# New engine orders, packed queries, one copy of the value sums per half tile, and the second normalisation on ScalarE

### Which function is being tuned?

```python
p = patches(x)                                        # 128 images, 16 patches of 768 values
h = concat([p @ tok_W.T + tok_b + pos_emb, txt], 1)   # (128, 48, 256)
x = layernorm(h) @ W_qkv + b_qkv                      # 768 columns
x = x.reshape(B, 16, 48, 48); q, k, v = split(x, 3, axis=-1)    # 16 heads, 48 positions, 16 wide
attn = softmax(q @ k.T * scale + causal_mask)
h = h + (attn @ v).reshape(B, 48, 256) @ W_out + b_out
z = layernorm(h)                                      # followed by a layernorm with gamma and beta
gamma = max(abs(xn))                                  # one maximum over the whole tensor
h = h + clip(xn * 128 / gamma) @ ternary(weight) * (gamma * beta / 128)
```

### What does the change do?

The loops over t are replaced by written-out orders for each engine. Besides:

- Queries are packed two to a 32-bit word, as float16, so `qp` and `qT` have half the size and the transpositions of queries on VectorE have half the elements. Keys stay as they were.
- The value sums of half a tile leave PSUM in one ScalarE instruction with 768 elements per partition in place of two with 384. Scores, values and their copies take the matching order of heads.
- The output projection has two parts in place of three: the first two row groups fill one bank and have one residual addition of 512 columns, the third has one of 256.
- z2 is made on ScalarE as scale * h + bias in three instructions; VectorE makes the bias, -mean * rs, for all three row groups in one instruction of 3 elements per partition.
- The two transpositions of z2 of a tile and the copies behind them stand one iteration later than before (`pe_turn_norm(s - 2, ...)`), and behind the loop for the last tile.

Helpers that only hold statements moved out of the loops (`act_turned`, `act_exp`, `pool_less`, `dve_scores`, `dve_norm1`, `dve_low1`, `dve_turn_outputs`, `dve_reciprocals`, `dve_outputs`) are left out of the diff, as are the heads of the pipeline and the order of GpSimd, which is subtractions 0 to 3, `pool_low` 0, subtraction 4, `pool_low` 1, subtraction 5, `power2`, subtraction 6, `pool_low` 2, subtraction 7, `power1`, with `pool_bias` behind subtraction 0.

```diff
-        qp = [sb(f"qp{i}", [P, J, 32]) for i in range(2)]
+        qp = [sb(f"qp{i}", [P, J // 2, 32]) for i in range(2)]
-        qT = [sb(f"qT{i}", [P, 32 * S]) for i in range(2)]
+        qT = [sb(f"qT{i}", [P, 32 * S // 2]) for i in range(2)]
...
-        qT16, kT16 = [halves(t) for t in qT], [halves(t) for t in kT]
+        qT16, kT16 = [t[:].bitcast(F16) for t in qT], [halves(t) for t in kT]
...
         def pe_iteration(pe, s, par, prev, cur, nxt, emb):
-            for t in range(8):
...
-                pe_stages(pe, s, par, prev, nxt, emb, t, 3)
+
+            if emb:
+                pe_embed(pe, s + 2, par, 0)
+            if prev:
+                pe_values(pe, s - 1, 1 - par, 6)
+            if cur:
+                pe_scores(pe, s, par, 0, None, prev)
+            if prev:
+                pe_turn(pe, s - 1, 1 - par, 7)
+            if s >= 2:
+                pe_turn_norm(pe, s - 2, 0)
+            if emb:
+                pe_embed(pe, s + 2, par, 1)
+            if cur:
+                pe_scores(pe, s, par, 1, 0, prev)
+                pe_scores(pe, s, par, 1, 1, prev)
+            if nxt:
+                pe_norm(pe, s + 1, 1 - par, 0, emb)
+                pe_norm(pe, s + 1, 1 - par, 1, emb)
+            if prev:
+                pe_values(pe, s - 1, 1 - par, 7)
+            if cur:
+                pe_turn(pe, s, par, 0)
+            if s >= 2:
+                pe_turn_norm(pe, s - 2, 1)
+            if cur:
+                pe_scores(pe, s, par, 2, 0, prev)
+                pe_scores(pe, s, par, 2, 1, prev)
+            if nxt:
+                pe_project(pe, s + 1, 1 - par, 0, 0)
+                pe_project(pe, s + 1, 1 - par, 0, 1)
+            if cur:
+                pe_values(pe, s, par, 0)
+                pe_scores(pe, s, par, 3, 0, prev)
+            if nxt:
+                pe_project(pe, s + 1, 1 - par, 1, 0)
+            if cur:
+                pe_turn(pe, s, par, 1)
+                pe_scores(pe, s, par, 3, 1, prev)
+            if prev:
+                pe_turn_outputs(pe, s - 1, 0)
+            if nxt:
+                pe_project(pe, s + 1, 1 - par, 1, 1)
+            if prev:
+                pe_turn_outputs(pe, s - 1, 1)
+            if cur:
+                pe_scores(pe, s, par, 4, 0, prev)
+                pe_scores(pe, s, par, 4, 1, prev)
+                pe_values(pe, s, par, 1)
+                pe_turn(pe, s, par, 2)
+            if s == 0:
+                pe.wait_ge(s_abs, 1)
+                pe_rows(pe, "mean")
+            if prev:
+                pe_project_out(pe, s - 1, 0)
+            if nxt:
+                pe_project(pe, s + 1, 1 - par, 2, 0)
+            if cur:
+                pe_turn(pe, s, par, 3)
+            if prev:
+                pe_project_out(pe, s - 1, 1)
+            if cur:
+                pe_values(pe, s, par, 2)
+                pe_scores(pe, s, par, 5, 0, prev)
+                pe_scores(pe, s, par, 5, 1, prev)
+                pe_values(pe, s, par, 3)
+                pe_scores(pe, s, par, 6, 0, prev)
+            if nxt:
+                pe_project(pe, s + 1, 1 - par, 2, 1)
+            if cur:
+                pe_turn(pe, s, par, 4)
+                pe_scores(pe, s, par, 6, 1, prev)
+            if nxt:
+                pe_turn_values(pe, s + 1, 1 - par, 0)
+            if cur:
+                pe_turn(pe, s, par, 5)
+            if nxt:
+                pe_turn_values(pe, s + 1, 1 - par, 1)
+            if cur:
+                pe_scores(pe, s, par, 7, 0, prev)
+                pe_scores(pe, s, par, 7, 1, prev)
+                pe_values(pe, s, par, 4)
+                pe_values(pe, s, par, 5)
+            if s == 0:
+                pe_columns(pe, "mean")
+            if cur:
+                pe_turn(pe, s, par, 6)
...
+        def pe_end(pe):
+
+            pe_turn_norm(pe, ST - 1, 0)
+            pe_turn_norm(pe, ST - 1, 1)
...
-                    g = 16 * hh + 2 * slot + v
+                    g = 16 * hh + 8 * (slot % 2) + 2 * (slot // 2) + v
                     for low in range(2):
                         mm = nc.tensor.matmul(psS[t % 2][64 * v:64 * v + S, slot, 0:S],
-                                              qT16[par][32 * c:32 * c + 32, g * S:(g + 1) * S, 1],
+                                              qT16[par][32 * c:32 * c + 32, g * S:(g + 1) * S],
...
-        EMBED = [(0, -1), (0, 1)]
-        NORM = (1, 1)
-        PROJECT = [(1, 3), (2, 1), (2, 2), (3, 0), (4, 1), (5, 1)]
-        VALUES = [(6, 1), (6, 3)]
-        OUTPUTS = [(2, 3), (3, 1)]
-        PROJECT_OUT = [(3, 3), (4, 2), (5, 0)]
-        NORM2 = [(7, 1), (7, 3)]
...
-        def pe_project_out(pe, s, r):
-            if r == 0:
+        def pe_project_out(pe, s, part):
+            if part == 0:
                 pe.wait_ge(c_ev, after(s, 2, 2))
                 if s == 0:
                     pe.wait_ge(w_o, 16 * 2)
             elif not last(s):
-                pe.wait_ge(w_ev, after(s, 3, r))
-            for k in range(KT):
-                mm = nc.tensor.matmul(C_bank(s, 2 + r)[:, 0:E], saT[:, k, r * P:(r + 1) * P], wo_sb[:, k, :],
-                                      start=(k == 0), stop=(k == KT - 1))
+                pe.wait_ge(w_ev, after(s, 2, 1))
+            for r in (0, 1) if part == 0 else (2,):
+                for k in range(KT):
+                    mm = nc.tensor.matmul(C_bank(s, 2 + part)[:, (r % 2) * E:(r % 2 + 1) * E],
+                                          saT[:, k, r * P:(r + 1) * P], wo_sb[:, k, :],
+                                          start=(k == 0), stop=(k == KT - 1))
             mm.then_inc(w_mm, 1)
 
         def pe_turn_norm(pe, s, k):
...
-                pe.wait_ge(w_ev, after(s, 3, 3))
+                pe.wait_ge(w_ev, after(s, 2, 2))
...
         def act_iteration(act, s, par, prev, cur, nxt, emb):
+            if prev:
+                act_turned(act, s - 1, 1 - par, 7)
+            if s >= 2:
+                act_norm2(act, s - 2, 0)
+            if cur:
+                act_exp(act, s, 0)
+            if nxt:
+                act_norm1(act, s + 1, 1 - par, 0)
+                act_norm1(act, s + 1, 1 - par, 1)
+            if prev:
+                act_half(act, s - 1, 1 - par, 7)
+            if cur:
+                act_turned(act, s, par, 0)
+                act_exp(act, s, 1)
+            if s >= 2:
+                act_norm2(act, s - 2, 1)
+            if cur:
+                act_turned(act, s, par, 1)
+            if prev:
+                act_outputs(act, s - 1, 0)
+                act_outputs(act, s - 1, 1)
+            if cur:
...
+            if cur:
+                act_turned(act, s, par, 5)
+                act_exp(act, s, 6)
+            if nxt:
+                act_values(act, s + 1, 1 - par, 1)
+            if cur:
+                act_turned(act, s, par, 6)
+                act_exp(act, s, 7)
+            if prev:
+                act_scale2(act, s - 1)
...
-            nc.scalar.activation(qp16[:, :, 0:D, 1], rows[:, :, 0:D], ACT.Copy).then_inc(qk_hi, 1)
+            nc.scalar.activation(qp16[:, :, 0:D, :], rows[:, :, 0:D].rearrange("p (i h) c -> p i c h", h=2),
+                                 ACT.Copy).then_inc(qk_hi, 1)
...
-            for hu in range(2):
-                dst = OT[:, :, 16 * hh:16 * hh + 16].rearrange("p s (k u v) -> p u k v s", u=2, v=2)[:, hu]
-                src = psO[hu][:, 0:8 * S].rearrange("p (k v s) -> p k v s", k=4, v=2)
-                a = nc.scalar.activation(dst, src, ACT.Copy)
-            a.then_inc(o_ev, 1)
+            dst = OT[:, :, 16 * hh:16 * hh + 16].rearrange("p s (u w) -> p u w s", u=2)
+            turned_o = pairs[1][:, :, 0:8 * S].rearrange("p u (w s) -> p u w s", s=S)
+            nc.scalar.activation(dst, turned_o, ACT.Copy).then_inc(o_ev, 1)
...
+        def act_scale2(act, s):
+
+            act.wait_ge(b2, after(s, 1, 1))
+            if not (s == 0):
+                act.wait_ge(t_mm, after(s - 1, 2, 2))
+            for r in range(R):
+                nc.scalar.activation(z2[:, r, :].unsqueeze(1), H[:, s:s + 1, r * E:(r + 1) * E], ACT.Identity,
+                                     bias=nb2[:, r:r + 1], scale=rs2[:, r:r + 1]).then_inc(zz2, 1)
+
...
-            nc.gpsimd.tensor_tensor(qp16[:, :, D:2 * D, 1], rows[:, :, 0:D], qp16[:, :, 0:D, 1],
-                                    ALU.subtract).then_inc(qk_lo, 1)
+            nc.gpsimd.tensor_tensor(qp16[:, :, D:2 * D, :], rows[:, :, 0:D].rearrange("p (i h) c -> p i c h", h=2),
+                                    qp16[:, :, 0:D, :], ALU.subtract).then_inc(qk_lo, 1)
...
         def dve_iteration(dve, s, par, prev, cur, nxt, emb):
+            if nxt:
+                dve_norm1(dve, s + 1)
+            if cur:
+                dve_scores(dve, s, 0, prev)
+            if emb:
+                dve_embed(dve, s + 2, par)
+            if cur:
+                dve_scores(dve, s, 1, prev)
+            if nxt:
+                dve_low1(dve, s + 1, 1 - par, 0)
```

(243 more changed lines are left out.)

196 lines of the change are left out of this document (45 added, 151 removed).

### What does the profiler show before the change?

How to read it: one execution, slowest core, us unless ns; L and a number is a source line. 1 busy time by engine, 2 the same in 40 slices (tenths; PEclk the granted TensorE clock), 3 DMA queues, 4 the chain that set the end, 5 groups by cost and what they waited for, 6 DMA issues and landing times.

```text
span 679.7 us, 23853 instructions
## 1 busy us (share of the span) xinstructions
PE 585.8 (86%) x10406; PEld 436.8 (64%) x10406; DVE 526.4 (77%) x984; ACT 318.0 (47%) x653; POOL 276.9 (41%) x313
## 2 busy tenths in 40 slices
PE   4479889899998989899899898998989899786497
PEld 3246667676666666667667676766676666665376
DVE  4666778887879796988787888879787978652697
ACT  0234636464555454545546374556564545532121
POOL 0145454545445362635263545444453635320000
PEclk9679999999899999999898999899989979876699
DMA  7301010101010101010100001010000000000044
GB/s 235 89 1 49 11 40 9 43 3 49 2 49 2 49 3 48 3 49 3 48 2 20 32 7 45 2 49 2 25 4 10 2 3 3 3 2 1 0 185 186
DMA packets 11848, 23.29 MB, mean 34 GB/s; under 512 B 2144, under 2 KB 5856, under 8 KB 11744
## 3 DMA queue, kind: packets, MB, share of 16 engines
q1 hardware_dynamic: 11744, 21.77, 9.7%
HBM read 13.37 MB, written 6.29 MB: 29 GB/s over the span
## 4 chain that ended last, share of the span: by engine, by line
PE 41%; DVE 35%; issue 11%; POOL 7%; ACT 3%; DMA 1%; SPq 1%; DVEq 0%; POOLq 0%; ACTq 0%
PE psA L377 6%; PE psA L352 6%; PE psO L312 6%; DVE Sm L590 5%; PE psS L283 5%; DVE qT L709 4%; PE psPC L296 4%; DVE O L618 4%; DVE z L662 4%; DVE kT L709 4%; DVE qkv L699 3%; POOL kp L563 3%; DVE mx L594 3%; PE psPC L417 3%; DVE st L714 3%
## 5 line engine op out<-in xcount | busy, mean ns | idle before, releaser
L538 POOL TENSOR_TENSOR Pr<-Sm,mx 128x384 f32<-128x384 f32 x128 | 109.7, 857 | 259.5 <-DVE mx L594 258.7
L453 ACT ACTIVATE PT<-psPC 128x384 f32<-128x384 f32 x128 | 64.4, 503 | 187.4 <-PE psPC L296 187.0
L590 DVE SCALAR_TENSOR_TENSOR Sm<-psS,small,mask 128x384 f32<-128x384 f32 x128 | 76.3, 596 | 83.2 <-PE psS L283 83.2
L377 PE MATMUL psA<-wq,hT 128*128 128x384 f16 x576 | 112.8, 335 | 19.2 <-DVE qkv L699 16.2
L312 PE MATMUL psO<-PT,vT 48*17 48x48 f32 x4096 | 114.4, 208 | 2.6 <-ACT PT L453 2.5
L312 PEld LDWEIGHTS psO<-PT,vT 48*17 48x17 f32 x4096 | 94.9, 96 | 33.1 <-issue 26.7
L283 PEld LDWEIGHTS psS<-kT,qT 32*48 32x48 f16 x4096 | 65.6, 97 | 42.5 <-issue 39.3
L296 PE MATMUL psPC<-ident,Pr 128*128 128x128 f32 x512 | 87.3, 296 | 0.0
L377 PEld LDWEIGHTS psA<-wq,hT 128*128 128x128 f16 x576 | 50.2, 100 | 54.9 <-DVE qkv L699 18.3
L283 PE MATMUL psS<-kT,qT 32*48 32x48 f16 x4096 | 82.1, 181 | 2.1 <-DVE kT L709 2.1
L594 DVE TENSOR_REDUCE mx<-Sm 128x8 f32<-128x384 f32 x128 | 70.8, 553 | 4.4
(11 more groups left out here) (102 smaller groups left out, 762.0 us busy)
## 6 DMA issues: line engine op xcount, KB each, us to landing
xp<-x_patches SPq DMA_DIRECT2D x16, 384.0 KB, 4.0
out<-H SPq DMA_DIRECT2D x16, 384.0 KB, 2.3
H<-txt_whole SPq DMA_DIRECT2D x16, 240.0 KB
H<-emb SPq DMA_DIRECT2D x32, 40.0 KB
tw_sb<-tok_w SPq DMA_DIRECT2D x1, 768.0 KB, 5.0
O<-w_qkv SPq DMA_DIRECT2D x1, 768.0 KB, 6.9
H<-emb SPq DMA_DIRECT2D x16, 48.0 KB
bq_sb<-b_qkv SPq DMA_DIRECT2D x1, 384.0 KB, 8.0
```

Source lines behind the costliest of these rows:

```text
L377: mm = nc.tensor.matmul(A_bank(par, 3 + 2 * r + ch)[:, 0:384], hT16[:, hw, k, r * P:(r + 1) * P], wq16[:, ww, k, ch * 384:(ch + 1) * 384], ...
L538: nc.gpsimd.tensor_tensor(Pr[t % 2][:, :, 0:S], Sm[t % 2][:], mx[t % 2][:].unsqueeze(2).to_broadcast([P, SLOTS, S]), ALU.subtract).then_in ...
L590: nc.vector.scalar_tensor_tensor(Sm[t % 2][:], psS[t % 2][:, :, 0:S], unscale, mask[:].unsqueeze(1).to_broadcast([P, SLOTS, S]), ALU.mult, ...
```

### How fast was the old version?

| quantity | value |
| --- | --- |
| time, median of 3 runs | 679.46 us (677.69 to 679.52) |
| the profiled execution | 681.56 us, span 679.7 us |
| TensorE matmul busy | 585.8 us, 86% |
| VectorE busy | 526.4 us, 77% |
| ScalarE busy | 318.0 us, 47% |
| GpSimd busy | 276.9 us, 41% |
| mean granted TensorE clock | 0.93 of full speed |
| chain that ended last | PE 41%, DVE 35%, issue 11%, POOL 7%, ACT 3% |

### Did it help?

Run time went down by 12.4%.

The changed kernel took 594.75 us (594.43 to 597.31) against 679.49 us before; the ratio is 0.876, with a 95% interval of 0.873 to 0.880. The prediction was 652 us, with a range down to 634 us.

A forecast was written before the change was run, and what follows sets the result against it. The prediction took the tile loop as bound by TensorE, VectorE close behind. Waits won, 16.2 (z2) + 7.6 (residual) + 8 (projection) = 32 us, less 5 us for new waits, gave 679.5 - 27 = 652 us, range 634 to 673 us.

The forecast's parts named there:

- The rival: All engines: the gain comes from about 3 us per tile taken from VectorE; new instructions in old orders 630 us or less.
- the limit named first: Tile loop: bound by TensorE, matmuls busy 31.45 of 34.5 us, with VectorE close behind at 27.96 us.
- the size of what could be won: Tile loop: matmul work stays the same, leaving roughly 3 us per tile of TensorE idle time, and the granted clock.
- The named waits: TensorE over 15 periods: 16.2 us for projection evacuation, 16.2 us for z2, 7.6 us for a residual addition, 40.0 in all.
- TensorE's waits for z2: TensorE over 15 periods: transposing z2 an iteration later should remove the whole wait, 16.2 us.
- The relief of VectorE: VectorE: loses z2 instructions, 2.0 us per tile, and 1.6 of 3.2 us query transpositions; half the evacuation wait won, 8 us.
- The term for the residual additions: TensorE over 15 periods: with one of three projection parts gone, most of this wait goes; 7.6 us counted.
- The granted clock: Tile loop: 0.95 in the period of 34.5 us, named as something that can be won, with no term in the sum.
- The strongest way to the other side: In-order TensorE waits for exponentials: old waits replaced by equal ones, 0.5 us more per 16 tiles, 687 us; slower 0.11.

### Why was the prediction wrong?

The prediction forecast 652 us, a gain of 27 us; the gain was 84.7 us. The main cause of the outcome is the rewritten orders of the engines: with the new instructions held fixed they took the kernel from 661.08 to 594.75 us. With the two transpositions of the second normalisation an iteration later everywhere, the four combinations are:

| | instructions of before | new instructions | difference |
| --- | --- | --- | --- |
| old orders | 668.98 us | 661.08 us | -7.9 us |
| new orders | 627.11 us | 594.75 us | -32.4 us |
| difference | -41.9 us | -66.3 us | |

(The kernel with 627.11 us already has the output projection in two parts. The four were timed in three series, in which the kernel before took 677.69, 679.49 and 680.51 us, so about 3 us of a difference can lie in that.) The new orders alone bring 42 us, and 66 us with the new instructions; the new instructions alone 8 us, and 32 us with the new orders. Part of these differences is the granted clock. The periods at the full clock leave it out: 35.10 and 34.53 us in the old orders, 32.14 and 30.7 us in the new. So per tile the orders bring 3.0 and 3.8 us, the instructions 0.6 and 1.4 us. The rival, that the work taken from VectorE makes the gain, has fallen: with 27.09 us of VectorE work per tile the period is 34.53 us in the old orders, and with 26.89 us it is 30.7 us in the new.

**The direction was right, and so was the limit named first.** TensorE bounds the tile loop. In the kernel after it has a share of 67% in the chain that ended last, where it had 41%, and its matmuls are busy for 30.38 of 30.72 us.

**The step that failed was the size of what could be won.** The prediction took the 31.45 us of matmul busy time in a stretch of 34.5 us as work that stays, and so only the remaining 3 us per tile as what could be won; its range ended at 634 us, 45 us below the kernel before. In fact the 15 periods became 79.3 us shorter. Matmul idle time in them fell from 50.6 to 11.5 us, or by 39 us, and matmul busy time, which the prediction held fixed, from 482.8 to 442.5 us, or by 40 us. About 9 us of these are the clock in the first twelve periods. The rest of the 84 us lies almost all in the head of the pipeline, 4.5 us, which the prediction expected to stay as it was. It goes with the new orders too: the first period began at 80.2 to 80.9 us in every kernel that had most of them, and at 82.1 to 85.0 us in the others. The busy time fell with 640 matmuls in every case at the full clock:

| kernel | period | matmul busy | weight loads busy |
| --- | --- | --- | --- |
| before | 35.27 us | 32.19 us | 23.91 us |
| new instructions, old orders, later transpositions | 34.53 us | 31.84 us | 23.99 us |
| after, TensorE's order of before | 34.28 us | 31.62 us | 23.98 us |
| after, VectorE's order of before | 32.58 us | 31.04 us | 24.00 us |
| new orders, instructions of before | 32.14 us | 30.72 us | 24.10 us |
| after | 30.72 us | 30.38 us | 24.01 us |

Matmul busy time shrinks with the period, 1.81 us from before to after, and the weight loads do not move. It is no shorter work: the mean time of one matmul stays the same within 1% in the three largest groups (203 and 203 ns, 328 and 327, 181 and 180), so the matmuls follow each other more closely. The time not covered by weight loads was 11.4 us before and is 6.7 us after. The 4.6 us gained per tile fit into it, but not into the 3.1 us that matmuls had left uncovered. Yet it is only an upper bound: 6.7 us are still left, and no run shows how much of them can be won. The Trainium skill says in Perfetto Trace Analysis, Identifying the Most-Contended Engine, that matmul busy share is a poor measure of the distance to the limit, since matmuls are pipelined, and the share of peak arithmetic and the busy share of weight loads are to be used in its place. This trace agrees as far as it goes: in the kernel before matmuls were busy for 86% of the span and weight loads for 64%, and it was the matmul time, not the weight-load time, that moved with the waits. That the busy time before held the tail of the last matmul ahead of each pause is a reading that fits these numbers; it was not measured by itself.

**The named waits were priced as if they were independent.** The prediction added up TensorE's waits for z2, for a residual addition and half of those for a projection, and took off 5 us for new ones: 27 us. As a total that was near, since 40.0 us of these waits went and 6.3 us came. That is partly luck, as the reasons term by term did not hold. Alone, the later transpositions took away the z2 wait of 1.3 us per tile, and the period fell by 0.17 us: TensorE waited 1.1 us for the keys of the next tile instead. TensorE's idle time hangs on loops through VectorE, GpSimd and ScalarE, and here the orders of TensorE and VectorE had to change together for the full gain. TensorE's order put back alone cost 55.0 us (649.72 us) and VectorE's alone 36.5 us (631.25 us), together more than the 66.3 us of all orders. So each needs the other. With TensorE's order put back, VectorE waited 4.3 us per tile for scores. What the new orders of ScalarE and GpSimd bring by themselves was not run.

**The relief of VectorE was counted too high and at the wrong place.** The prediction let it halve the wait for the evacuation of a projection. In the old orders with the later transpositions the new instructions left that wait as it was, 11.7 us in 14 tiles against 12.2 us; in the new orders it is gone even with the old instructions, so the orders took it away. The packed query transpositions save 0.75 us per tile, not 1.6, as half the elements take 807 in place of 1,056 ns. The three z2 instructions on ScalarE take 1.6 us, where 1.2 us had been taken from a copy of another shape, and the offset instruction takes 0.78 us. The 1.4 us per tile that these changes bring in the new orders lie where the chain of waits ran over z2 and the query transposition, directly ahead of the next tile's first scores on VectorE. Which of the new instructions brings how much was not run apart. The term for the residual additions held: the 7.7 us of waits for them in the old orders were gone with the projection in two parts.

**The granted clock was seen, but left out of the sum.** Before, six periods had a stretch of 3.4 us at 1.2 GHz and took 1.5 us longer each, 9 us in all. After, TensorE was granted 2.4 GHz without a break from about 49 to 512 us. The sum is then 12 periods times 4.58 us, plus 9.1 us, plus 15.1 us in the last three periods, or 79.2 us, against 79.3 us measured.

**The strongest way to the other side exists, but not in this kernel.** The prediction feared that TensorE would wait for the exponentials of ScalarE, up to 687 us. After the change these waits came to 0.6 us in 15 tiles, and 2.1 us for the copies behind them. A near relative of that fear did come true in a trial, with the new instructions in the old orders and the transpositions at their old place: 704.55 us, with TensorE waiting 3.0 us per tile for z2, since ScalarE reached it only behind the exponential of the seventh of the eight units. The change avoids this by transposing z2 an iteration later; with that move the same kernel took 661.08 us.

### What carries over to other kernels?

In a pipeline over several engines, don't take TensorE's matmul busy time as a floor. Set the weight-load time against the period too, and take the rest as an upper bound of what an order may win: here 4.6 of 11.4 us were won. Read the granted clock apart from the periods: here it was worth 9 us. Before moving work to an idle engine, look at what stands ahead of it in that engine's queue, and move its consumer away if need be. Removing one wait of a loop through several engines mostly shows the next; look for the order that takes them all.

### What did the runs show of the hardware?

**VectorE and GpSimd delay each other, and the order decides who pays.** In the old orders VectorE's scaling of the attention outputs (128x768) stood beside two instructions of GpSimd, and took 1,341 ns; GpSimd's addition of the output bias took 2,538 ns. The three parts of VectorE's first normalisation, beside a subtraction of GpSimd, took 575 ns each in the mean. In the new orders the same instructions take 958, 1,818 and 408 ns. In the kernel before they stood like this (start, us, instruction):

```profile
303.02 0.83 POOL L538 TENSOR_TENSOR Pr<-Sm,mx 128x384 f32<-128x384 f32 x1 [4.39 <-DVE mx L594]
303.32 1.34 DVE L627 TENSOR_TENSOR z<-O 128x768 f32<-128x768 f32 x1
...
303.80 2.54 POOL L545 TENSOR_TENSOR H<-H,bo_sb 128x768 f32<-128x768 f32 x1
```

The scaling begins during GpSimd's subtraction and takes 0.38 us longer than 958 ns, and GpSimd's next addition begins during the scaling and takes 0.72 us longer than 1,818 ns.

**A 3-element instruction took 0.77 us.** In the kernel after, VectorE's offset instruction starts during GpSimd's subtraction for the keys and ends 0.03 us after it:

```profile
316.15 1.28 POOL L708 TENSOR_TENSOR kp<-qkv,kp 128x512 f16<-128x512 f32 x1
...
316.69 0.77 DVE L862 SCALAR_TENSOR_TENSOR small<-mv,small 128x3 f32<-128x3 f32 x1
```

With VectorE's order put back it stands in a pause of GpSimd in the tiles looked at, and the same instruction took 152 ns at the median. The Trainium skill states in SBUF — State Buffer, Who interferes with whom, that a VectorE instruction with two inputs in SBUF contends with a GpSimd instruction that reads SBUF, and that the order of issue decides which of them blocks. The trace agrees for the offset instruction, by its end beside GpSimd's, and roughly for the scaling and the addition, each of which is long by about the rest of the one before it.
